# A two-layer CIN tower on one core: dense part moved between a tile's turns and its z sums, the next tile's first turn ahead of y, field groups 3 and 4 handled last

**Profile.** How to read it: one execution, slowest core, us unless ns; L and a number is a source line. 1 busy time by engine, 2 the same in 40 slices (tenths; PEclk the granted TensorE clock), 3 DMA queues, 4 the chain that set the end, 5 groups by cost and what they waited for, 6 DMA issues and landing times.

```text
span 261.7 us, 3253 instructions
## 1 busy us (share of the span) xinstructions
PE 147.9 (57%) x1169; PEld 128.8 (49%) x1169; DVE 100.0 (38%) x377; ACT 90.8 (35%) x299; POOL 85.8 (33%) x96
## 2 busy tenths in 40 slices
PE   0791000000004084040179998899989998999896
PEld 0680000000001061010034997798989898989894
DVE  6980000000070000060069999200679167916401
ACT  1540000000001101010288788965349534953212
POOL 4777777777777777750000000000000000000000
PEclk9998555555555565555559999999999999999999
DMA  7541100010101010000000110000000000000000
GB/s 212 205 99 13 15 14 13 13 15 13 13 14 14 14 13 13 13 12 0 1 3 0 32 52 12 9 1 3 0 11 9 3 1 11 10 0 3 8 12 2
DMA packets 7350, 5.86 MB, mean 22 GB/s; under 512 B 3473, under 2 KB 6805, under 8 KB 7206
## 3 DMA queue, kind: packets, MB, share of 16 engines
q1 hardware_dynamic: 3710, 3.35, 4.5%
q0 software_dynamic: 2816, 1.45, 4.0%
q10 hardware_dynamic: 808, 0.86, 1.0%
HBM read 5.18 MB, written 0.00 MB: 20 GB/s over the span
## 4 chain that ended last, share of the span: by engine, by line
PE 42%; another core or an unknown queue 41%; ACT 10%; DMA 3%; issue 2%; SPq 0%; ACTq 0%
PE p_zh L846 11%; PE p_t L825 11%; PE p_t L833 6%; DMA region<-in_L_rec_W 3%; ACT e_diag L317 3%; PE p_zh L809 2%; PE p_t L809 2%; PE p_x L886 2%; PE p_zh L886 1%; ACT region L408 1%; PE p_t L789 1%; ACT region L445 1%; PE p_x L846 1%; PE p_zh L853 1%
## 5 line engine op out<-in xcount | busy, mean ns | idle before, releaser
L292 POOL DMA_INDIRECT rows<-in_tbl,idx x88 | 84.9, 965 | 29.3 <-issue 26.5
L809 PE MATMUL p_t<-S,region 128*128 128x352 f32 (+1 forms) x26 | 14.3, 680 | 79.3 <-issue 65.1
L809 PEld LDWEIGHTS p_t<-S,region 128*128 128x128 f32 x26 | 6.3, 263 | 84.8 <-issue 83.9
L846 PE MATMUL p_zh<-region 124*128 124x128 f32 x256 | 29.6, 276 | 3.1 <-ACT region L327 3.1
L401 ACT COPY region<-p_t 128x14 f32<-128x14 f32 x6 | 0.9, 194 | 86.5 <-remote 86.5
L846 PEld LDWEIGHTS p_zh<-region 124*128 124x128 f32 x256 | 28.9, 192 | 3.5 <-ACT region L327 3.4
L317 ACT COPY e_diag<-eT 32x160 f32<-32x160 f32 (+2 forms) x80 | 28.7, 359 | 0.9
L735 DVE COPY L<-p_t 74x208 f32<-74x208 f32 x24 | 8.9, 371 | 40.3 <-PE p_t L833 40.3
L809 PE MATMUL p_zh<-S,region 128*128 128x352 f32 (+1 forms) x26 | 12.7, 618 | 18.3 <-ACT region L408 9.7
L325 ACT COPY region<-p_t 124x352 f32<-124x352 f32 x32 | 14.5, 452 | 22.2 <-PE p_t L825 21.3
L607 DVE TENSOR_TENSOR region<-region 128x14 f32<-128x14 f32 (+10 forms) x11 | 2.9, 301 | 49.0 <-ACT region L408 28.0
(11 more groups left out here) (115 smaller groups left out, 231.4 us busy)
## 6 DMA issues: line engine op xcount, KB each, us to landing
region<-in_L_rec_W SPq DMA_DIRECT2D x1, 1664.0 KB
rows<-in_tbl,idx POOLq DMA_INDIRECT x88
wt<-in_W_top SPq DMA_DIRECT2D x1, 512.0 KB
region<-in_W_top SPq DMA_DIRECT2D x1, 512.0 KB
region<-in_tbl ACTq DMA_DIRECT2D x4, 125.0 KB
w<-in_L_rec_W ACTq DMA_DIRECT2D x1, 338.0 KB, 3.2
gmix<-L SPq DMA_DIRECT2D x4, 56.0 KB
gmix<-L SPq DMA_DIRECT2D x4, 30.0 KB
```

The source lines that it names most:

```text
L292: pool.indirect_dma_start(rows[:, t, f * EMB:(f + 1) * EMB], None, tables[f], bass.IndirectOffsetOnAxis(ap=idx[:, t, f:f + 1], axis=0),).t ...
L809: last = nc.tensor.matmul(p_f[n % 2][:, j1 - 1 - j, 0:width], w2T[:, j, :], S[:, 0:width], start=True, stop=True)
L846: last = nc.tensor.matmul(out, w, x, start=(n == 0), stop=(n == len(terms) - 1))
```

**Old kernel.**

| what | value |
|---|---|
| time, median of 3 runs | 265.17 us (263.52 to 266.08) |
| the profiled execution | 263.52 us, of which 261.7 us are the span |
| PE busy (matmuls) | 147.9 us, 57% of the span |
| PE busy (weight loads) | 128.8 us, 49% |
| DVE busy | 100.0 us, 38% |
| ACT busy | 90.8 us, 35% |
| POOL busy | 85.8 us, 33% |

**Computes.**

```python
e = stack([tbl_f[ids[:, f]] for f in range(26)], axis=1)          # (512, 26, 32)
x1 = einsum('bik,bjk,hij->bhk', e, e, W1) + b1                    # (512, 128, 32)
x2 = einsum('bik,bjk,hij->bhk', x1, e, W2) + b2                   # (512, 128, 32)
z = sum(concat([x1, x2], axis=1), axis=-1)                        # (512, 256)
h = concat([z, dense_ctx], axis=1)                                # (512, 272)
h1 = relu(h @ W_top1 + b_top1)                                    # 512 columns
h2 = relu(h1 @ W_top2 + b_top2)                                   # 256 columns
y = h2 @ W_top3                                                   # (512, 1)
```

**Modification.** Nothing is computed differently; only orders and waits change, and one pair of banks is swapped.

- PE: `dense_part(t + 1)` goes from behind `h2_sums(t)` to behind the turns of tile t + 1, ahead of `z_sums(t + 1)`. The first of those turns goes ahead of `y_sums(t)`, the other seven stay behind it.
- PE, once: the banks of the `wsym` transposes swap places, so that the ninth bank is p_x; `dense_part(0)` waits for eight copies instead of nine, and the wait for the ninth stands behind it.
- PE and ACT, first half: the dense transposes go from ahead of `look_up(0)` to behind slice 1 of F, and `save_dense` from behind `save_f(0)` to behind `save_f(2)`. The waits that protect the shared banks are split accordingly: `look_up(0)` waits for four copies of W2's transposes, `look_up(1)` for all seven.
- ACT, per tile: spread groups 0 to 2, save z, spread group 3, save h1, spread group 4, save h2, the first copy of turn 0, save y, the first copies of turns 1 to 7.
- DVE, per tile: transposes and products of groups 0 to 2 as before, then transpose and products of group 3, then of group 4.

```diff
--- before.py
+++ after.py
@@ -176,7 +176,7 @@
         p_z2, p_h1, p_x, p_w = p_zh[:, 0, :], p_zh[:, 1, :], ps("p_x"), ps("p_w")
         p_w2 = [p_t[0][0], p_t[0][1], p_w, p_x]
         p_f = [p_t1, p_zh]
-        p_wt = [p_w, p_x]
+        p_wt = [p_x, p_w]
         p_over, p_rows = p_t[1] + [p_z2, p_h1], [p_x, p_w, p_z2, p_h1]
 
         ids_in, w1_in, w2_in, b1_in, small_in, dense_in, top_in = map(
@@ -407,10 +407,10 @@
                 c0, c1 = (KEPT if j0 < A else XU), (FW if j0 >= TOP else FW0)
                 nc.scalar.copy(F[:, j0:j1, c0 - KEPT:c1 - KEPT][:, ::-1, :], banks[:, :, c0:c1]).then_inc(f_saved, 1)
 
-            save_f(0)
-            save_dense()
-            for n in range(1, len(SLICES)):
+            for n in range(len(SLICES)):
                 save_f(n)
+                if n == 2:
+                    save_dense()
                 if n == 3:
                     act.wait_ge(s_ready_dve, 1)
                     nc.scalar.copy(wsym[:, Z1_ONE, 1:ROWS0], S[:, 1:ROWS0]).then_inc(wsym_z1, 1)
@@ -445,14 +445,16 @@
                 nc.scalar.copy(WT[0:ROWS0, 4 * i:4 * i + n, :],
                                p_wt[i % 2][0:ROWS0, 0:n * P].rearrange("p (s h) -> p s h", h=P)).then_inc(wt_saved, 1)
             for t in range(1, TILES):
-                for g in range(NG - 1):
+                for g in range(NG - 2):
                     spread(t, g)
                 save_z(t - 1)
+                spread(t, NG - 2)
+                save_h1(t - 1)
                 spread(t, NG - 1)
-                save_h1(t - 1)
                 save_h2(t - 1)
+                save_first(t, 0)
                 save_y(t - 1)
-                for k in range(TURNS):
+                for k in range(1, TURNS):
                     save_first(t, k)
             save_z(LAST)
             save_h1(LAST)
@@ -740,10 +742,12 @@
                                       sums[0:HALF, NEW:NEW + UPPER, :, :]).then_inc(t_saved[1], 1)
 
             for t in range(1, TILES):
-                for g in range(NG):
+                for g in range(NG - 2):
                     rows_to_columns(t, g)
-                for g in range(NG):
+                for g in range(NG - 2):
                     products(t, g)
+                group(t, NG - 2)
+                group(t, NG - 1)
 
                 dve.wait_ge(mix_in[t - 1], 16 * MOVES)
                 for k in range(TURNS):
@@ -788,12 +792,7 @@
                 for j in range(j0, j1):
                     last = nc.tensor.transpose(p_w2[i % 4][:, (j - j0) * P:(j - j0 + 1) * P], w2[:, :, j], ident[:, :])
                 last.then_inc(w2t_done, 1)
-            pe.wait_ge(dense_in, 16)
-            pe.wait_ge(w2t_saved, 5)
-            for t in range(TILES):
-                last = nc.tensor.matmul(p_t[0][0][0:DENSE, t * P:(t + 1) * P], dense_rows[:, t, :], ident[:, :],
-                                        start=True, stop=True)
-            last.then_inc(dense_t, 1)
+            pe.wait_ge(w2t_saved, 4)
             pe.wait_ge(table_in, 16 * NL)
             look_up(0)
             pe.wait_ge(hot_ready, 2 * TILES)
@@ -810,7 +809,15 @@
                                             start=True, stop=True)
                 last.then_inc(f_done, 1)
 
+                if n == 1:
+                    pe.wait_ge(dense_in, 16)
+                    pe.wait_ge(w2t_saved, 5)
+                    for t in range(TILES):
+                        last = nc.tensor.matmul(p_t[0][0][0:DENSE, t * P:(t + 1) * P], dense_rows[:, t, :], ident[:, :],
+                                                start=True, stop=True)
+                    last.then_inc(dense_t, 1)
                 if n == 3:
+                    pe.wait_ge(w2t_saved, len(W2T))
                     look_up(1)
             pe.wait_ge(f_saved, len(SLICES) - 1)
             look_up(2)
@@ -835,11 +842,10 @@
                         e_diag[t % 2][:, s, :, slot(CUT):COLS], start=True, stop=True)
                 last.then_inc(t_done[1], 1)
 
-            def turns(t):
+            def first_turn(t):
                 pe.wait_ge(pairs_ready, NG * (t + 1))
                 pe.wait_ge(diag_ready, NG * (t + 1))
-                for k in range(TURNS):
-                    turn(t, k)
+                turn(t, 0)
 
             def weighted(out, terms):
                 for n, (w, x) in enumerate(terms):
@@ -899,7 +905,9 @@
 
             pe.wait_ge(f_saved, len(SLICES))
             pe.wait_ge(dense_saved, 1)
-            turns(0)
+            first_turn(0)
+            for k in range(1, TURNS):
+                turn(0, k)
 
             pe.wait_ge(rows_ready, 2)
             pe.wait_ge(wsym_ready, 1)
@@ -911,19 +919,23 @@
                     last = nc.tensor.transpose(p_wt[i % 2][0:ROWS0, (s % 4) * P:(s % 4 + 1) * P],
                                                wsym[:, s, 0:ROWS0], ident[:, :])
                 last.then_inc(wt_done, 1)
-            pe.wait_ge(wt_saved, WT_BANKS)
+
+            pe.wait_ge(wt_saved, WT_BANKS - 1)
             pe.wait_ge(rows_ready, TILES)
             pe.wait_ge(top_in, 16 * 4)
             dense_part(0)
+            pe.wait_ge(wt_saved, WT_BANKS)
             for t in range(TILES):
                 z_sums(t)
                 h1_sums(t)
                 h2_sums(t)
                 if t < LAST:
-                    dense_part(t + 1)
+                    first_turn(t + 1)
                 y_sums(t)
                 if t < LAST:
-                    turns(t + 1)
+                    for k in range(1, TURNS):
+                        turn(t + 1, k)
+                    dense_part(t + 1)
 
 
 # ---- launch: one core; inputs and outputs as the reference has them ----
```

**After the run.** Run time went down by 1.7%.

The changed kernel takes 261.16 us at the median of 9 runs (260.08 to 261.71), the kernel before 266.13 of 10 (263.52 to 266.41). The ratio is 0.9825 [0.9796, 0.9853]: faster, by 4.7 us (0.0175 x 266.13). The profiled execution takes 260.49 us, its span 258.7; against 263.52 and 261.7 that is 3.03 us less. So the pair of profiled executions shows the forecast 3.1, and the medians show about 1.5 us more. Most of what follows deals with that difference.

What follows compares the result with a forecast made beforehand. Bounds: TensorE's late signals in the first half, then TensorE's work tile after tile. Three tiles at 0.85 (2.55) plus 0.57 give 3.1 us, from the median 265.17 to 262.1; range 258.5 to 265.2 (forecast's own 260 to 264.5).

Steps and rivals of the forecast that it cites:

- the forecast 3.1: Whole kernel: 2.55 us from three moved dense parts in the tile loop plus 0.57 from tile 0's dense part.
- Dense part: Tile loop: moved from behind the h2 sums, where it costs 1.09 us, into the 1.02 behind the last turn; cost 0.
- Rival D: Tile loop: dense part runs behind VectorE's copies, not beside them; only 0.57 gained, 264.6 us; 0.25 together with A.
- Groups 3 and 4 last: Tile loop, ScalarE: the longer group 3 between z and h1 makes h1 and the h2 sums later by 0.17 us.
- the joint: Where the first turn follows the h2 sums and needs group 4's spread: ready with 0.09 us to spare.
- rival A: Group 4 reaches the first turn late, or the first half ends one slice later; about 263.3 us; 0.25 together with D.
- the first of the signs of being wrong: Tile loop: the prediction would be wrong if the first turn waits on a spread; no size given.
- First turn ahead of y: Tile loop: the turn covers the 0.66 us of h2 activations, so y finds h2 ready; breaking the row costs 0.07.
- First half: Dense transposes and their copy moved to where TensorE and ScalarE stand still: gain taken as 0, bounds rivals B and C.
- B: First half: one more late TensorE signal stands in line, costing 9.45 to 15.75 us; 271.6 us; chance 0.09.
- C: First half: earlier release of slices 0 and 1 carries through to slice 4; 3.04 us more gain, 259.1; chance 0.14.
- Dense part of tile 0: Once only, behind the last weight transposes: starts at 166.0 instead of 166.57; gain 0.57 us, bounds 0.4 and 0.67.

Runs made afterwards that it cites:

- the kernel with the old order: Changed kernel with spread groups ordered as before: groups 0 to 3 ahead of z, group 4 between z and h1; 258.53 us, ratio 0.9781, repeated 258.57.
- The once-only part alone: Kernel before with only the wsym transposes' banks swapped and tile 0's dense part one copy earlier; 262.13 us, ratio 0.9947.
- the two parts measured alone: Kernel before with only the swapped banks and earlier tile 0 dense part, ratio 0.9947; kernel before with only the tile loop's changes, ratio 0.9933.
- the repetition: The whole change, unedited, run again against the kernel before on one chip; 259.69 us, ratio 0.9849 [0.98, 0.9899].

**Why the prediction was right, and where it was not.**

**Dense part: right behind the last turn.** The cost there was put at 0 with 0.1 as the bound; the distance to the z sums is 1.71 before and after. Rival D is refuted. What the z sums follow now can't be told apart: DVE's copies end 0.10 ahead of them, at 192.46 (192.13 + 0.33), and TensorE itself is free then, as the dense part starts at 191.48 and takes 1.08 (166.02 to 167.10 in tile 0). The 0.09 that the prediction left TensorE there was not to spare. What I missed is 0.08 at the old place: the dense part started 0.31 behind h2's last pair (205.99 - 205.68) where a turn that waits for nothing starts 0.23 behind it, so it cost 1.17 there and not 1.09.

**Groups 3 and 4 last: right for h2, too kind in the joint.** The later h2 was forecast at 0.17 and measured 0.18. Group 4's spread ends at 204.63 (203.40 + 1.23) and the first turn starts at 204.73, 0.03 later behind the last pair than in the kernel with the old order; its first part then takes 0.07 more. Its first weight load starts 0.23 behind that pair (204.70 - 204.47), with the old order 0.12 (203.61 - 203.49). So about 0.10 per tile is lost, which is rival A at a quarter of the 0.4 that I gave it, and the first of the signs of being wrong, that the first turn waits on a spread, came true by that much. The step that failed is the 0.09 to spare. It was counted to the recorded end of the h2 sums, 206.24, but TensorE goes on before that end: 0.23 behind the start of the last pair is 205.68 + 0.17 + 0.23 = 206.08 in the prediction's own figures, and group 4 was due at 206.15.

**First turn ahead of y: right.** y finds h2 ready; the old place costs 0.72. Breaking the row of turns costs 0.04 where no spread is late: from first turn to y is 1.47 in the kernel with the old order (205.19 - 203.72), from turn to turn within the row 1.43 (189.96 - 188.53). I took 0.07.

**Per tile: 0.85 forecast, 26.30 - 25.45 = 0.85 measured,** in all three intervals to within 0.02; but that the sum is exact is luck, as the terms that it missed cancel: 1.09 + 0.08 - 0.18 - 0.04 - 0.10 = 0.85.

**First half: 0, right.** B and C are refuted by all twelve profiles with 88 gathers: the wait for slice 4 ends between 128.79 and 129.14, whatever the waits before it. The reason given against B, that the long waits stop soon after the gathers, is borne out by the run with twelve more gathers. C failed for the same reason: the signals came one place earlier, and the end did not move.

**Dense part of tile 0: right in the profiled pair, too small in others.** Forecast 0.57; in the profiled pair it is 0.62 (first turn to z sums 167.65 - 148.40 = 19.25 before, 167.10 - 148.47 = 18.63 after). What the term left out is the clock behind the idle time. The once-only part alone gave 1.4 us [0.5, 2.4] by its ratio. I had read the idle 0.57 ahead of dense(0) from one execution, the lowest of ten, in which the clock held. Of the four profiles of kernels that leave that place idle, three show the clock at 1.2 GHz in the z sums behind it, which costs 27.84 - 26.30 = 1.54 in the one shown first. Of the nine profiles of kernels that fill it, none does. If three executions in four pay 1.54, an estimate from four profiles, the change is worth 1.2 more on average than the sum, and 3.1 + 1.2 = 4.3 lies inside the measured 3.9 to 5.4. That the clock falls only where the place stands idle is shown by these profiles. That this accounts for the rest of the medians is not: the time of the run with two unread matmuls did not confirm it, and the two parts measured alone add up to 3.2 (1.4 + 1.8, each known to about 1 us), where the whole gave 4.7 and, repeated, 4.0, and the two together, without the first half's part, 5.0. Executions also differ without any fall. The profiled one of the change with the first half as before took 261.15 with the clock up in all its z sums, the median of its six runs is 259.18; the later rise of the clock described below is part of that, the rest is open.

So 262.1 was 0.9 us too high, and the ratio that it stood for, 262.1 / 265.17 = 0.988, lies outside the interval of the first result, though inside that of the repetition. That the time came so near is partly luck. The gain was 4.7 and not 3.1, and the base of 265.17, a median of three runs, lay 0.96 below that of ten, 266.13, from which the same sum gives 263.0. The mechanisms of the loop and of the first half were as forecast, but for the joint at the first turn.

**What to carry to other kernels.**

A sum made on one profiled execution holds for that execution: where the timed runs spread over more than the effect, find out first what differs between two profiles of the same kernel, stretch by stretch with the granted clock. Work that one engine needs late is best put into a place where that engine stands idle anyway; here eight matmuls cost 1.09 us behind h2 and nothing behind the last turn. A part of a change that only fits by 0.1 us deserves its own run: the new group order was the one part that cost time, and leaving it out gives the fastest kernel.

**What the runs showed of the hardware.**

**The clock falls during dense work, behind small gaps.** In the profile of the kernel before taken again, PE makes the last transposes with gaps of 0.18 to 0.60 us between them, then stands idle for 0.57, then works without a gap; and in this dense work the lower level is granted. With the 0.57 filled the clock held in every profile; with it left idle it held once too, in the first one, behind the same gaps, so what decides between the two is not settled. The Trainium skill ("TensorE: Matmul & The Clock Gate", section "A second HAM failure mode: psum-queue depth-cycling") tells of a bf16 kernel in which short, frequent idle times of TensorE between groups of matmuls made its clock go to and fro between the two levels. The three traces with a fall agree in part: they show the short idle times ahead of it, but one fall and one rise, which cost 1.4 to 1.6 us by the first interval of z sums.

**The clock also rises at different times.** From slice 6 of F on, at about 130, TensorE works again after 14.27 us of idling in the kernel before; its granted clock goes from 0.50 to 1.00 between 136 and 139. In the twelve profiles with 88 gathers the mean of that stretch runs from 0.98 down to 0.58, and the first turn starts between 147.95 (the group order of before, repeated; 0.98) and 149.19 (y ahead of the first turn; 0.58). So up to 1.2 us of the time of one execution is settled here, whatever the change does in the loop; what sets the moment is not shown.

**TensorE's signals are late as long as gathers run.** The look-up's work, over at 16.65 in the kernel after and at 18.30 before, is seen by DVE at 47.03 and at 72.85. The other way a signal passes at once: ACT's copy of slice 0 ends at 54.60 in the kernel after, and TensorE starts slice 2 at 54.75. The last late wait ends 12.7 us behind the last gather (128.99 - 116.29), between 12.0 and 13.6 in the twelve profiles with 88 gathers, and 14.6 behind it (145.84 - 131.24) with twelve gathers more. Why the signals wait is not shown; no run without gathers was made.
